# First layer norm of a gated-delta-rule block on row tiles, transposed behind the norm; gate products and later modulation in other places

## The edit

The first norm now works on tiles of 128 tokens with tokens on partitions, in four pairs of tiles: `bn_stats` and `bn_aggr` on VectorE give mean and variance, GpSimd raises the variance to the power -1/2, VectorE writes the normalised rows, TensorE transposes them, and ScalarE scales and shifts them on the way out of PSUM into `hT`. The gate products stand in the first block, pair by pair. The first block loads and computes two of the six modulation vectors; the products of the other four stand in the second block, on TensorE behind the transposes of the gate sums and ahead of the first head's transposes, and their small VectorE steps stand in the first head's `cols`. Filling `XI` goes from GpSimd to ScalarE, behind the sigmoid, and filling `XF` and `lmask` goes to the start of GpSimd's second block. The loads have a new order, and x is passed in twice, by rows and (own tokens) by channels.

```diff
+        later_mods = sb_mid("wmod_later", [P, KT, 4 * DM])
+        scT = sb_mid("silu_of_c", [P, KT])
+        ipat = sb_mid("ipat", [P, 64])
+        lmask_words = sb_mid("lmask_words", [P, 64], mybir.dt.uint32)
+        bo = mid.enter_context(nc.psum_tensor("bo", [P, BLK], F32))
...
+            PAIR = OWN // P
+            xt = sb("x_rows", [P, NT, DM], ctx=c1)
+            xn = sb("x_rows_normal", [P, NT, DM], ctx=c1)
+            stats = sb("x_stats", [P, NT, 6], ctx=c1)
+            moments = sb("x_moments", [P, NT, 2], ctx=c1)
+            rstd = sb("x_rstd", [P, NT], ctx=c1)
...
-            psB = c1.enter_context(nc.psum_tensor("psB1", [P, 4, BLK], F32))
+            wmod = sb("wmod", [P, KT, 2 * DM], ctx=c1)
+            tr = [c1.enter_context(nc.psum_tensor(f"x_columns{g}", [P, KT, OWN], F32)) for g in range(PER_BATCH)]
+            ps_mod = c1.enter_context(nc.psum_tensor("first_mods", [P, BLK], F32))
             block = c1.enter_context(nc.Block())
...
+                sp.dma_start(cT[:], d_c).then_inc(s_loadc, 16)
+                sp.dma_start(xt[:, pair(0)], d_x[:, pair(0)]).then_inc(s_loadx[0], 16)
                 sp.dma_start(ident, d_cst[:, 0]).then_inc(s_loadi, 16)
...
+                sp.dma_start(xt[:, pair(1)], d_x[:, pair(1)]).then_inc(s_loadx[1], 16)
+                sp.dma_start(wmod[:], d_wmod[:, :, 0:2 * DM]).then_inc(s_loadf, 16)
+                sp.dma_start(valid[:], d_valid.partition_broadcast(P)).then_inc(s_loadf, 16)
+                for g in range(2, PER_BATCH):
+                    sp.dma_start(xt[:, pair(g)], d_x[:, pair(g)]).then_inc(s_loadx[g], 16)
+                for dst, src in ((wba[:], d_wba), (tri, d_cst[:, 2]), (dt[:], d_dt.partition_broadcast(P)),
+                                 (alog[:], d_alog.partition_broadcast(P))):
                     sp.dma_start(dst, src).then_inc(s_load, 16)
...
                 for n in range(2):
                     sp.dma_start(wq[n][:], d_wqkv[n]).then_inc(ld_w[n], 16)
                     sp.dma_start(cw[n][:], d_conv[n]).then_inc(ld_w[n], 16)
...
+                    if n == 0:
+                        sp.dma_start(ipat[:], d_ipat).then_inc(s_loadp, 16)
+                        sp.dma_start(lmask_words[:], d_lmask).then_inc(s_loadp, 16)
+                sp.dma_start(later_mods[:], d_wmod[:, :, 2 * DM:]).then_inc(s_loadl, 16)
+                sp.dma_start(means, d_cst[:, 3]).then_inc(s_loadn, 16)
+                for dst, src in ((normw[:], d_norm), (x_own[:], d_xo)):
+                    sp.dma_start(dst, src).then_inc(s_loadk, 16)
...
+                def columns_of(g):
+
+                    pe.wait_ge(s_xn, g + 1)
+                    for kt in range(KT):
+                        for j in range(PAIR):
+                            last = nc.tensor.transpose(tr[g][:, kt, j * P:(j + 1) * P],
+                                                       xn[:, g * PAIR + j, kt * P:(kt + 1) * P], ident)
+                    last.then_inc(s_tr, 1)
+
+                def gate_products(g):
+
+                    pe.wait_ge(s_h, KT * (g + 1))
+                    for t in range(g * PAIR, (g + 1) * PAIR):
                         for kt in range(KT):
-                            mm = nc.tensor.matmul(psB[:, bank, m:m + 1], wmod[:, kt, m * P:(m + 1) * P],
-                                                  scT[:, kt:kt + 1], start=(kt == 0), stop=(kt == KT - 1))
-                    mm.then_inc(s_mod, 1)
-
-                def first_mods():
-                    pe.wait_ge(s_silu, 1)
-                    modulation(range(0, 2), 2)
-
-                def ready(n):
-                    if n == 0:
-                        pe.wait_ge(s_loadm, 16)
-                    pe.wait_ge(s_loadx[n], 16)
-
-                ln_pe(pe, s_ln, BLK, NBLK, means, xT, xsq, diag, psA, psB, ready, first_mods)
-                pe.wait_ge(s_load, 16 * 7)
-                modulation(range(2, 6), 3)
+                            last = nc.tensor.matmul(bo[:, t * 2 * HV:(t + 1) * 2 * HV], hT[:, kt, t * P:(t + 1) * P],
+                                                    wba[:, kt, :], start=(kt == 0), stop=(kt == KT - 1))
+                    last.then_inc(s_ba, 1)
+
+                pe.wait_ge(s_loadi, 16)
+                columns_of(0)
+                pe.wait_ge(s_silu, 1)
+                pe.wait_ge(s_loadf, 32)
+                for m in range(2 * KT):
+                    for kt in range(KT):
+                        last = nc.tensor.matmul(ps_mod[:, m:m + 1], wmod[:, kt, m * P:(m + 1) * P], scT[:, kt:kt + 1],
+                                                start=(kt == 0), stop=(kt == KT - 1))
+                last.then_inc(s_mod, 1)
+                columns_of(1)
+                columns_of(2)
+                pe.wait_ge(s_load, 16 * 4)
+                gate_products(0)
+                columns_of(3)
+                for g in range(1, PER_BATCH):
+                    gate_products(g)
 
             @block.scalar
             def _(act):
-                act.wait_ge(s_loadc, 48)
+                act.wait_ge(s_loadc, 16)
                 nc.scalar.activation(scT[:], cT[:], ACT.Silu).then_inc(s_silu, 1)
-                ln_act(act, s_ln, BLK, NBLK, xc, xsq, small, lambda kt, g: shifts[:, kt, g:g + 1], (s_shift, PER_BATCH))
+                act.wait_ge(s_load, 16 * 4)
+                nc.scalar.activation(alog[:], alog[:], ACT.Exp).then_inc(s_eA, 1)
+                act.wait_ge(s_shift, PER_BATCH)
+                for g in range(PER_BATCH):
+                    act.wait_ge(s_tr, g + 1)
+                    for kt in range(KT):
+                        nc.scalar.activation(hT[:, kt, g * OWN:(g + 1) * OWN], tr[g][:, kt, :], ACT.Identity,
+                                             bias=shifts[:, kt, g:g + 1], scale=mod[:, 1, kt:kt + 1]).then_inc(s_h, 1)
...
-                pool.wait_ge(s_loadp, 32)
-                pool.wait_ge(s_loadi, 16)
-                g_.tensor_copy(lmask[:], lmask_words[:])
-                for i in range(LV):
-                    g_.tensor_scalar(XI[i][:, 0], ident.unsqueeze(1).to_broadcast([P, GU, P]), C_X, None, ALU.mult)
-                g_.tensor_copy(XF[:], ipat[:].unsqueeze(1).to_broadcast([P, GU, 64]))
+                for g in range(PER_BATCH):
+                    pool.wait_ge(s_mom, g + 1)
+                    g_.tensor_tensor(rstd[:, pair(g)], moments[:, pair(g), 1], neghalf[:],
+                                     ALU.pow).then_inc(s_rstd, 1)
 
...
+                def rows_moments(g):
+
+                    dve.wait_ge(s_loadx[g], 16)
+                    for t in range(g * PAIR, (g + 1) * PAIR):
+                        v.bn_stats(stats[:, t, :], xt[:, t, :]).then_inc(s_stat, 1)
+                    for t in range(g * PAIR, (g + 1) * PAIR):
+                        dve.wait_ge(s_stat, t + g * PAIR + 1)
+                        last = v.bn_aggr(moments[:, t, :], stats[:, t, :])
+                    last.then_inc(s_stat, PAIR)
+                    dve.wait_ge(s_stat, 2 * PAIR * (g + 1))
+                    v.tensor_scalar(moments[:, pair(g), 1], moments[:, pair(g), 1], EPS_LN, None,
+                                    ALU.add).then_inc(s_mom, 1)
+
+                def rows_normal(g):
+
+                    dve.wait_ge(s_rstd, g + 1)
+                    for t in range(g * PAIR, (g + 1) * PAIR):
+                        last = v.tensor_scalar(xn[:, t, :], xt[:, t, :], moments[:, t, 0:1], rstd[:, t:t + 1],
+                                               ALU.subtract, ALU.mult)
+                    last.then_inc(s_xn, 1)
 
                 def first_mods():
                     dve.wait_ge(s_mod, 1)
-                    dve.wait_ge(s_loadc, 48)
-                    link(nc.vector.tensor_copy(mod[:, 0:2].rearrange("p m k -> p (m k)"), psB[:, 2, 0:2 * KT]))
-                    link(nc.vector.tensor_scalar(mod[:, 1], mod[:, 1], 1.0, None, ALU.add))
+                    dve.wait_ge(s_loadf, 32)
+                    v.tensor_scalar(mod[:, 1], ps_mod[:, KT:2 * KT], 1.0, None, ALU.add).then_inc(s_one, 1)
+                    v.tensor_copy(mod[:, 0], ps_mod[:, 0:KT]).then_inc(s_one, 1)
+                    dve.wait_ge(s_one, 2)
                     for g in range(PER_BATCH):
-                        nc.vector.tensor_scalar(shifts[:, :, g], mod[:, 0], valid[:, g:g + 1], None,
-                                                ALU.mult).then_inc(s_shift, 1)
-
-                for n in range(NBLK):
-                    ln_centre(dve, s_ln, BLK, n, xT, xc, psA)
-                dve.wait_ge(s_loadi, 16)
-                ln_dve(dve, s_ln, BLK, NBLK, xc, diag, small, psA, psB, 1, first_mods)
-                dve.wait_ge(s_mod, 2)
-                nc.vector.tensor_copy(mod[:, 2:].rearrange("p m k -> p (m k)"), psB[:, 3, 2 * KT:6 * KT])
+                        v.tensor_scalar(shifts[:, :, g], mod[:, 0], valid[:, g:g + 1], None,
+                                        ALU.mult).then_inc(s_shift, 1)
+
+                rows_moments(0)
+                rows_moments(1)
```

(131 more changed lines are left out.)

7 lines of the change are left out of this document (removed).

## The program it belongs to

```python
mod = (_silu(L0_c) @ L0_wmod).reshape(L0_c.shape[0], 6, 1, -1)
sa, ca, ga, sb, cb, gb = (mod[:, 0], mod[:, 1], mod[:, 2], mod[:, 3], mod[:, 4], mod[:, 5])
ga = (2 * (ga >= 0) - 1) * jnp.maximum(jnp.abs(ga), 0.25)
gb = (2 * (gb >= 0) - 1) * jnp.maximum(jnp.abs(gb), 0.25)
h = _layernorm(x, axis=-1) * (1 + ca) + sa
x = x + ga * attention(h)
h = _layernorm(x, axis=-1) * (1 + cb) + sb
x = x + gb * experts_and_shared(h)
...
# in attention(h)
mixed_qkvz = jnp.einsum('bsd,od->bso', x, W_qkvz)
mixed_ba = jnp.einsum('bsd,od->bso', x, W_ba)
...
beta = jax.nn.sigmoid(b)
g = -jnp.exp(A_log) * jax.nn.softplus(a + dt_bias)
core = _chunk_gated_delta_rule(q, k, v, g, beta)
```

## Where the time went without the edit

| | |
|---|---|
| time, 2 runs | 991.83 us median (989.86 to 993.79) |
| the profiled execution | 993.62 us; span of its slowest core (core 3) 992.1 us |
| spans of the eight cores | 974.4, 978.7, 979.4, 992.1, 978.3, 973.2, 988.4, 977.8 us |
| busy on core 3 | TensorE 863.7, VectorE 783.4, ScalarE 699.9, GpSimd 471.3 us |
| granted clock, 0 to 150 us, in 40ths of the span | 8557697 and then 9 |

### Profiler output for the unedited kernel

One profiled execution on the slowest core, in us unless ns is written; L12 is line 12 of the kernel. 1 busy time (PEld: TensorE's weight loads), 2 busy tenths in 40 slices (PEclk: granted clock), 3 DMA queues, 4 the chain that ended last, 5 costly groups with the idle time before them and its releaser, 6 DMA issues. The chain is left out here.

```text
span 992.1 us, 30431 instructions; the slowest of 8 cores (973.2 to 992.1 us)
## 1 busy us (share of the span) xinstructions
PE 863.7 (87%) x9258; PEld 665.9 (67%) x9258; DVE 783.4 (79%) x1867; ACT 699.9 (71%) x1722; POOL 471.3 (48%) x434
## 2 busy tenths in 40 slices
PE   6836588988999999999999998999989998887888
PEld 4623557666777677777776777777776767675676
DVE  3466888897989898989998989898989999653231
ACT  2344677696878788879897888787878887562231
POOL 5044455555565555655555465555545565110021
PEclk8557697999999999999999999999999999999999
DMA  6013332533343334333333343434343322200420
GB/s 174 1 48 97 70 69 57 88 74 83 58 100 60 99 60 98 67 91 63 96 71 86 56 103 50 108 50 108 50 100 58 103 34 61 44 13 12 153 91 11
DMA packets 229729, 72.31 MB, mean 73 GB/s; under 512 B 174889, under 2 KB 216873, under 8 KB 229572
## 3 DMA queue, kind: packets, MB, share of 16 engines
q1 hardware_dynamic: 229572, 70.36, 31.8%
HBM read 48.96 MB, written 21.36 MB: 71 GB/s over the span
## 5 line engine op out<-in xcount | busy, mean ns | idle before, releaser
L714 PE MATMUL pp<-hT,wq 128*128 128x512 f32 (+1 forms) x448 | 195.8, 573 | 2.8 <-DVE gb L1230 2.2
L1420 POOL TENSOR_TENSOR gb<-gb,columns 128x1024 f32<-128x1024 f32 x32 | 73.0, 2280 | 181.1 <-DVE last_sum L1190 181.1
L714 PEld LDWEIGHTS pp<-hT,wq 128*128 128x128 f32 x448 | 85.3, 194 | 72.5 <-issue 68.2
L1182 DVE SCALAR_TENSOR_TENSOR vT<-raw_v,cw,vT 128x1024 f32<-128x1024 f32 x96 | 130.5, 1361 | 1.9 <-ACT vT L948 1.8
L772 PE MATMUL pp<-T,N 128*128 128x64 f16 x2304 | 85.8, 194 | 23.2 <-DMA T<-block_inverses 19.2
L772 PEld LDWEIGHTS pp<-T,N 128*128 128x128 f16 x2304 | 80.5, 99 | 26.9 <-issue 25.8
L1431 POOL TENSOR_TENSOR N<-gb,N 128x512 f16<-128x512 f32 x64 | 77.5, 1212 | 42.7 <-ACT N L1000 41.7
L1063 ACT ACTIVATE yl<-bk,slc 128x128 f32<-128x128 f32 x224 | 71.0, 375 | 36.0 <-PE bk L845 35.7
L806 PE MATMUL tb<-T_transposed,XI 128*128 128x64 f16 x2304 | 95.3, 194 | 0.7 <-DVE T_transposed L1271 0.4
L825 PE MATMUL bk<-S,kT 128*128 128x256 f32 x224 | 72.7, 407 | 14.2 <-DVE S L1301 11.7
L806 PEld LDWEIGHTS tb<-T_transposed,XI 128*128 128x128 f16 x2304 | 80.6, 99 | 5.1 <-issue 3.8
(11 more groups left out here) (233 smaller groups left out, 2114.2 us busy)
## 6 DMA issues: line engine op xcount, KB each, us to landing
gb<-gate_rows SPq DMA_DIRECT2D x32, 512.0 KB, 5.1
n_rows<-gb SPq DMA_DIRECT2D x64, 256.0 KB, 2.8
wq<-in_wqkv SPq DMA_DIRECT2D x16, 512.0 KB, 3.3
block_inverses<-WH SPq DMA_DIRECT2D x32, 128.0 KB, 2.2
wz<-in_wz SPq DMA_DIRECT2D x16, 256.0 KB, 3.2
wo<-in_wo SPq DMA_DIRECT2D x16, 256.0 KB, 3.2
NB<-n_rows SPq DMA_DIRECT2D x16, 128.0 KB, 3.9
T<-block_inverses SPq DMA_DIRECT2D x128, 16.0 KB, 2.6
```

Source lines behind the costliest of these rows:

```text
L714: last = mm(ps[:, 0:at.stop - at.start], wq[n % 2][:, kt, co:co + HD], hT[:, kt, at], start=(kt == 0), stop=(kt == KT - 1))
L1182: v.scalar_tensor_tensor(x, raw[t][:, k:k + x.shape[1]], w, x, ALU.mult, ALU.add).then_inc(s_conv[t], 1)
L1420: g_.tensor_tensor(gb[:, us, :], gb[:, us, :], columns[:, 0, n, us].unsqueeze(2).to_broadcast([P, GU, P]), ALU.subtract).then_inc(s_sub, 1)
```

## Expected

One serial chain (loads, norm, modulation, gate products, VectorE gate steps) was taken to bound the kernel's start. 991.8 us less 13.1 saved plus 0.8 given back made 979.5, rounded to 979 us, range 971 to 987.

## Measured

New time over old: 0.9959, so close to no change.

| | before | after |
|---|---|---|
| median | 991.93 us (42 runs, 982.41 to 1066.14) | 986.61 us (43 runs, 982.76 to 1053.6) |
| after / before | | 0.9959, 95% interval 0.9945 to 0.9973 |
| spans of the cores, profiled execution | 973.2 to 992.1 us, mean 980.3 | 968.7 to 982.1 us, mean 975.1 |

The change makes the kernel faster by 4.1 us by the ratio (0.0041 x 991.9), where 12.8 were forecast.

What follows compares the result with a forecast made beforehand.

Steps and rivals of the forecast that it cites:

- everything behind the first convolution tap: Heads, from the first tap (55.72 us before) on: expected to move forward by what is saved ahead of it.
- The sum at the start: Start to VectorE taking up `bo`: 27.5 us instead of 40.6, 13.1 us saved.
- The products of the first two modulation vectors: First block, TensorE: last load by about 9 us, then 8 products in 3.4 us, to about 13.5 us.
- the third pair of tiles: First block, norm: a wait of some 3 us for this pair, with `bo` done at about 27 us.
- The chain from the gate products to the first tap: VectorE taking up `bo` to the first convolution tap: 15.1 us, expected unchanged.
- the four later modulation vectors: Behind the gate transposes: products of 6.83 us end just before the first head's transposes, so they cost nothing.
- their small steps on VectorE: First head's `cols`: twelve steps, about 3 us, mostly in VectorE's idle 2.48 us; up to 1 us lost.
- The rival named in the prediction: Heads: restarted earlier, they meet other clock dips and the pipeline loses more than it gained, 994 us; no separate chance given.

## Review

### Why the prediction was wrong

The forecast was 979 us (971 to 987), 12.8 us less than before. The kernel took 986.6 us against 991.9, just inside that range, but by the ratio of 0.9959 it gained 4.1 us, a third of what was forecast.

**The step that failed** is the one that looked safest: that everything behind the first convolution tap, the first step of the heads, would move forward whole. The tap did come 10.3 us earlier (45.9 instead of 56.2 us, mean of the cores), but by the ratio only 4.1 us of it reached the end.

**Main cause: the change moved the TensorE code of the heads, and there the program runs slower.** Some 6 us are lost behind the first tap, with the same work at the same granted clock. The first part of the program is 52 TensorE instructions shorter than it was, so everything behind it lies elsewhere in the blocks of 256 instructions in which TensorE's code arrives (20,744 instructions in 81 packets). With 52 empty instructions put in TensorE's idle time at the start and nothing else, the changed kernel took 0.9897 (0.9854 to 0.9941) of the old one, 10.2 us less, and its first tap was where the changed kernel has it (45.6 us): practically the whole gain of the start arrived at the end. By the mean over cores and executions, which scatters less, it lost 0.8 us (-0.6 to 2.3) behind the tap. The changed kernel with a delay in front, whose TensorE code lies in a third place, began its heads 2.2 us before the old one's and still took 1.0031 (1.0002 to 1.0060) of it; it lost 4.9 us (3.2 to 6.5). The reverse points the same way, more weakly: the old kernel with its code moved to the changed one's place lost 3.8 us (0.4 to 7.2) beyond what its delayed start explains. The place is not all of it: the old kernel with only the later products moved, and the changed kernel with the code of all engines moved back, lost 2.6 and 2.1 us behind the tap though their TensorE code lies as before.

**The sum at the start was nearly right: 13.1 us forecast, 11.7 measured** (VectorE takes up the gate products at 29.5 us instead of 41.2, mean of the cores). The products of the first two modulation vectors were put at about 10 us and ran from 12.3 us, and the third pair of tiles reached TensorE at 20.5 us after an idle wait of 3.9 us, since VectorE normalises it only behind the first modulation vectors.

**The chain from the gate products to the first tap was to stay at 15.1 us, and that missed a table load.** It takes 16.4 us now (29.58 to 46.00 us). Before, ScalarE loaded the table of the exponential in the 7 us in which it waited for the gate products; in the changed kernel the load of 1.28 us stands between the chain's third and fourth step, on the path.

**Right: the four later modulation vectors cost nothing on TensorE and 0.6 us on VectorE.** Their products of 6.84 us end at 52.3 us, before the first head's transposes at 52.93 us, which come 6.93 us behind the tap as before (6.94); their small steps on VectorE were given up to 1 us.

**Ruled out.** The rival named in the prediction, that the earlier heads meet other dips of the clock, is not what happened: behind the first tap the cores spent 55.3 us at the lower clock before and 56.1 us after, and from 300 us on both kernels' cores have 0.99 or 1.00. Memory placement is not it either: the old kernel with the new placement took 0.9990 (0.9963 to 1.0016).

Open: how a place in the code costs time. That late fetches do it is argued and not shown. TensorE stands still now and then without a visible wait, but from head 0 to head 15 this adds up to 11.4 us in the old kernel, 10.3 us in the changed one and 11.9 us with the 52 empty instructions, so it is shortest where the time was lost. What is longest in the changed kernel are TensorE's waits for VectorE (results `gb`, `S` and `R` of the heads): 19.2 us against 15.8 and 16.0. Only one number of empty instructions was tried on TensorE alone, and the changed kernel was not timed beside it. In the profiled executions the heads 4 to 14 of the run with 52 empty instructions took only 2.5 us less than the changed kernel's (541.6 against 544.1 us); the rest of the 6 us is known from the timed runs alone, whose intervals leave 0.4 to 12 us for it between their extremes (0.9945 - 0.9941, 0.9973 - 0.9854). The means over cores and executions are 976.8 and 969.5 us, 7.3 us apart, from different series.

### What to carry to other kernels

When a change shortens the start of a long unrolled program and part of the gain is missing at the end, the place of the later code may have taken it, as 52 instructions of TensorE did here (0.9897 against 0.9959). Test it by putting empty instructions of one engine into its idle time ahead of that code, and look up first what one of them takes (here 0.15 us on TensorE). Compare not only the slowest core but the mean over the cores, which scattered less here (40 executions of the changed kernel lay within 974.3 to 980.6 us by it). When work moves between blocks, follow ScalarE's functions in order: the table load of 1.28 us that lay in idle time before landed on the chain here.

### What the runs showed of the hardware

- The place of TensorE's code, 52 instructions nearer to the start, was worth some 0.006 of the time (0.9897 against 0.9959), more than the 0.0041 that the change brought as it stands.
- Instructions arrive over two DMA queues: in the kernel before, 81 packets of 16,384 bytes for TensorE's 20,744 instructions (256 a packet), and 76 of 8,192 bytes for the 9,687 of the other engines (127.5 a packet).
- A bare semaphore increment takes 0.15 us on TensorE, 0.093 us on VectorE and 0.073 us on ScalarE, from start to start; with 124 of them on VectorE and on GpSimd at the start of the changed kernel the first tap came 4.5 us later.
